# First context loaded by rows with a root on ScalarE, and routing started earlier in a gated cross-attention block

**Profile.** The page is one execution under the profiler, slowest core; times in us unless marked ns, Lnnn a source line. Parts: engine busy times, 40 slices in busy tenths (PEclk is TensorE's granted clock), DMA queues, the critical chain, the costliest instruction groups (busy, mean ns, idle before and its releaser), DMA issues.

```text
span 176.2 us, 3537 instructions; the slowest of 8 cores (175.2 to 176.2 us)
## 1 busy us (share of the span) xinstructions
PE 168.3 (95%) x1320; PEld 142.8 (81%) x1320; DVE 106.9 (61%) x260; ACT 107.0 (61%) x233; POOL 73.7 (42%) x90
## 2 busy tenths in 40 slices
PE   6899999999999999999999899999979999999983
PEld 6768879967776777788677679769979999999982
DVE  0689753433756564345574773536599898985552
ACT  3174587465996597874565482646856876733440
POOL 2387857711899969996073341153300000000000
PEclk9999999999999999999999999999999999999999
DMA  4998430076001940000000000199996000000001
GB/s 122 222 275 327 111 136 0 0 222 280 6 2 48 292 166 4 0 0 0 4 0 0 0 6 0 44 280 308 285 326 272 0 4 0 0 4 0 2 2 52
DMA packets 3699, 16.74 MB, mean 95 GB/s; under 512 B 552, under 2 KB 1000, under 8 KB 2914
## 3 DMA queue, kind: packets, MB, share of 16 engines
q1 hardware_dynamic: 3672, 16.50, 29.9%
q10 hardware_dynamic: 10, 0.02, 0.1%
HBM read 16.29 MB, written 0.23 MB: 94 GB/s over the span
## 4 chain that ended last, share of the span: by engine, by line
PE 74%; ACT 7%; DVE 5%; POOL 5%; issue 4%; DMA 3%; POOLq 1%; DVEq 0%
PE bank L418 15%; PE bank L420 14%; PE bank L419 14%; PE bank L554 6%; PE bank L597 6%; PE bank L571 6%; PE bank L470 3%; PE bank L479 3%; PE bank L462 3%; DMA ctx_raw<-in_ctx 3%; POOL w_l L1441 2%; ACT prob L851 1%; POOL wo_l L1384 1%; ACT w_h L879 1%; PE bank L433 1%
## 5 line engine op out<-in xcount | busy, mean ns | idle before, releaser
L1095 DVE TENSOR_REDUCE nmax<-bank 112x1 f32<-112x487 f32 x32 | 19.8, 659 | 21.1 <-PE bank L554 21.1
L1404 POOL TENSOR_SCALAR prob<-prob,rinv 112x487 f32<-112x487 f32 x32 | 21.6, 686 | 24.3 <-DVE rinv L1102 24.3
L851 ACT ACTIVATE prob<-bank,nmax 112x487 f32<-112x487 f32 x32 | 21.0, 662 | 11.7 <-DVE nmax L1095 11.6
L419 PE MATMUL bank<-xnT_h,w_l 128*128 128x224 f32 (+1 forms) x94 | 25.7, 273 | 0.0
L418 PE MATMUL bank<-xnT_h,w_h 128*128 128x224 f32 (+1 forms) x94 | 25.7, 273 | 0.0
L420 PE MATMUL bank<-xnT_l,w_h 128*128 128x224 f32 (+1 forms) x94 | 25.7, 273 | 0.0
L1441 POOL TENSOR_TENSOR w_l<-raw,w_h 128x360 fp32r<-128x360 f32 x24 | 22.4, 958 | 5.4 <-ACT w_h L879 5.3
L989 ACT ACTIVATE sl<-bank 128x224 f32<-128x224 f32 (+1 forms) x26 | 9.2, 356 | 18.0 <-PE bank L420 17.8
L420 PEld LDWEIGHTS bank<-xnT_l,w_h 128*128 128x128 f32 (+1 forms) x94 | 17.9, 190 | 0.0
L419 PEld LDWEIGHTS bank<-xnT_h,w_l 128*128 128x128 f32 (+1 forms) x94 | 17.8, 189 | 0.0
L418 PEld LDWEIGHTS bank<-xnT_h,w_h 128*128 128x128 f32 (+1 forms) x94 | 17.8, 189 | 0.0
(11 more groups left out here) (142 smaller groups left out, 413.4 us busy)
## 6 DMA issues: line engine op xcount, KB each, us to landing
raw<-in_experts SPq DMA_DIRECT2D x5, 1392.0 KB, 8.9
raw<-in_experts SPq DMA_DIRECT2D x5, 768.0 KB, 10.8
wq<-in_wq SPq DMA_DIRECT2D x1, 1024.0 KB, 10.3
raw<-in_wv SPq DMA_DIRECT2D x2, 512.0 KB, 11.0
raw<-in_wo SPq DMA_DIRECT2D x2, 512.0 KB, 5.6
raw<-in_wk SPq DMA_DIRECT2D x3, 256.0 KB, 6.7
ctx_raw<-in_ctx SPq DMA_DIRECT2D x2, 360.0 KB
raw<-in_wk_first SPq DMA_DIRECT2D x1, 288.0 KB, 4.6
```

Of the source, the lines that this page charges most:

```text
L419: pe.matmul(out_ap, s_lo, m_hi, start=False, stop=False)
L851: act.activation(prob[:, n % 4, 0:SK], score_banks(b, j)[u][0:L, 0:SK], ACT.Exp, bias=nmax[:, n:n + 1], accum_out=rsum[:, n:n + 1]).then_i ...
L1095: dve.tensor_reduce(nmax[:, n:n + 1], score_banks(b, j)[u][0:L, 0:SK], AX.X, ALU.max, negate=True).then_inc(maxed, 1)
L1404: pool.tensor_scalar(prob[:, n % 4, 0:SK], prob[:, n % 4, 0:SK], rinv[:, n:n + 1], 1.0, ALU.mult, ALU.mult).then_inc(normed, 1)
```

**Starting point.**

| | us |
|---|---|
| median of 3 runs | 178.17 (178.08 to 178.29) |
| the profiled execution | 178.03 |
| its span on the slowest core | 176.2 |
| TensorE matmul busy | 168.3 (95%) |
| VectorE busy | 106.9 (61%) |
| ScalarE busy | 107.0 (61%) |
| GpSimd busy | 73.7 (42%) |
| granted TensorE clock, all slices | full |

**Reference program.**

```python
def ref(x, ctx, g_xattn, g_ffn, Wq, Wkv, Wo, ln1_w, ln1_b, ln2_w, ln2_b, gate_w, experts...):
    lat = (x - mean(x)) / sqrt(var(x) + 1e-5)              # per row, 112 rows a batch
    xn = layernorm(ctx, ln1_w, ln1_b)                      # 375 rows a batch, width 256
    ln = layernorm(lat, ln2_w, ln2_b)
    q = ln @ Wq
    k, v = split(concat([xn, ln]) @ Wkv)                   # 487 keys, 16 heads of 64
    x = x + tanh(g_xattn) * softmax(q k^T * scale) v @ Wo
    y = layernorm(x)
    scores = softmax(y @ gate_w.T)                         # 4 experts, top 2, weights normalised
    y = sum_e comb[e] * (silu(y @ eg.T) * (y @ eu.T)) @ ed.T + shared expert
    return x + tanh(g_ffn) * y
```

**Modification.** The first context is loaded in three transfers, one for each of the three rows that a partition holds, and each row's statistics wait only for their transfer. The reciprocal root of the first context's and the first latents' variances is a square root on ScalarE and a reciprocal on VectorE (it was an addition on VectorE and a power on GpSimd; the second batch keeps these). ScalarE's exponential and tanh are first called after the fourth key copy. The identity products ahead of the first rows are 13, not 17. The second loop turn carries no expert piece, and the others are spread over the later turns. ScalarE copies the second tokens before an expert piece, and VectorE does the first two routing steps before the first units' low part.

```diff
-WARM = (17, 3)
+WARM = (13, 3)
...
-        EARLY = [[], [(1, 0)], [(1, 1)], [(1, 2)], [(1, 3), (1, 4)], [(1, 5), (0, 0)],
-                 [(0, 1), (0, 2)], [(0, 3)]]
+        EARLY = [[], [], [(1, 0)], [(1, 1)], [(1, 2), (1, 3)], [(1, 4), (1, 5)],
+                 [(0, 0), (0, 1)], [(0, 2), (0, 3)]]
...
-            load_ctx(0, 0, SR - ODD)
+            for r in range(CT):
+                sp.dma_start(ctx_raw[0:SR - ODD, 0, r, :],
+                             ctx_in[0, 0:CT * (SR - ODD), :].rearrange("(p r) d -> p r d", r=CT)
+                             [:, r, :]).then_inc(ctx_row[r], 16)
             load_x(0)
...
-            act.activation(unread[:, :], neghalf[:, 0:1], ACT.Exp)
-            act.wait_ge(wk_in[0], 16)
-            act.activation(tgate[:, :], gates, ACT.Tanh).then_inc(tanh_done, 1)
+            act.activation(unread[:, :], eps[:, 0:1], ACT.Sqrt)
+            act.wait_ge(c_aggr, CT)
+            act.activation(ve[:, 0, 0:CT], mv[:, 0, 0:CT, 1], ACT.Sqrt, bias=eps[0:SR, 0:1]
+                           ).then_inc(c_root, 1)
+            act.wait_ge(x_aggr, 1)
+            act.activation(ve[0:L, 0, CT:CT + 1], mv[0:L, 0, CT, 1:2], ACT.Sqrt,
+                           bias=eps[0:L, 1:2], scale=1 + EPS).then_inc(x_root, 1)
             key_weights_hi(0)
...
                 keys_hi(0, j)
                 if j == 2:
                     value_weights_hi(0)
+                if j == 3:
+                    act.activation(unread[:, :], neghalf[:, 0:1], ACT.Exp)
+                    act.activation(tgate[:, :], gates, ACT.Tanh).then_inc(tanh_done, 1)
...
             silu_rows(0)
+            tokens_hi(1)
             early_expert_hi(0, IN_LOOP)
-            tokens_hi(1)
             silu_rows(1)
...
+            def first_context_rstd():
+                dve.wait_ge(c_root, 1)
+                dve.reciprocal(rstd[:, 0, 0:CT], ve[:, 0, 0:CT]).then_inc(c_rstd, 1)
+
+            def first_latent_rstd():
+                dve.wait_ge(x_root, 1)
+                dve.reciprocal(rstd[lat, 0, CT:CT + 1], ve[lat, 0, CT:CT + 1]).then_inc(x_rstd, 1)
...
             def context_stats(b, r):
-                dve.wait_ge(ctx_loaded[b], 32)
+                if b == 0:
+                    dve.wait_ge(ctx_row[r], 16)
+                    dve.wait_ge(ctx_loaded[0], 16)
+                else:
+                    dve.wait_ge(ctx_loaded[1], 32)
                 dve.bn_stats(st[:, b, r, :], ctx_raw[:, b, r, :]).then_inc(c_stats, 1)
...
             for r in range(CT):
                 context_stats(0, r)
-            context_var(0)
-            context_eps(0)
+                if r > 0:
+                    context_var(0, r - 1)
+            context_var(0, CT - 1)
             latent_stats(0)
+            first_context_rstd()
             for r in range(CT):
                 context_norm(0, r)
+                if r == 0:
+                    latent_var(0)
+            first_latent_rstd()
             latent_norm(0)
...
             multiply_rows(0)
             multiply_rows(1)
+            for i in range(2):
+                route_step(i)
             token_units_lo(0)
...
                     units_lo(n - 1)
-                    for i in range(ROUTED):
+                    for i in range(2, ROUTED):
                         route_step(i)
...
-            context_rstd(0)
-            latent_rstd(0)
             pool.wait_ge(context_done, CT)
```

More of the change, by code:

```diff
@@ L103, in flamingo_block @@
         neghalf = sb(life, "neghalf", [P, CT])
+        eps = sb(life, "eps", [P, 2])
         unread = sb(life, "unread", [P, 1])
@@ L235, in flamingo_block @@
         ctx_loaded = [sem(f"ctx_loaded{b}") for b in range(B)]
+        ctx_row = [sem(f"ctx_row{r}") for r in range(CT)]
         wk_in = [sem(f"wk_in{i}") for i in range(KPARTS)]
@@ L244, in flamingo_block @@
         c_stats, c_aggr, c_var, c_rstd = map(sem, ("c_stats", "c_aggr", "c_var", "c_rstd"))
+        c_root, x_root = map(sem, ("c_root", "x_root"))
         ctx_turned = sem("ctx_turned")
@@ L626, in keep_clock @@
                     pe.matmul(bV[:, 0:P], ident[:, :], ident[:, :], start=True, stop=True)
-            pe.wait_ge(const_set, 6)
+            pe.wait_ge(const_set, 8)
             keep_clock(WARM[0])
@@ L873, in _ @@
                           .rearrange("(p r) d -> p r d", r=CT)).then_inc(ctx_loaded[0], 16)
-            act.wait_ge(const_set, 6)
+            act.wait_ge(const_set, 8)
             def early_expert_hi(e, i):
@@ L1014, in latent_stats, with latent_var, latent_eps @@
                 dve.bn_stats(st[lat, b, CT, :], x1[:, b, :]).then_inc(x_stats, 1)
+            def latent_var(b):
                 dve.wait_ge(x_stats, b + 1)
                 dve.bn_aggr(mv[lat, b, CT, :], st[lat, b, CT, :]).then_inc(x_aggr, 1)
+            def first_context_rstd():
[4 more added lines that the diff above has]
+                dve.reciprocal(rstd[lat, 0, CT:CT + 1], ve[lat, 0, CT:CT + 1]).then_inc(x_rstd, 1)
+            def latent_eps(b):
                 dve.wait_ge(x_aggr, b + 1)
@@ L1027, in context_stats, with context_var @@
             def context_stats(b, r):
-                dve.wait_ge(ctx_loaded[b], 32)
-                dve.bn_stats(st[:, b, r, :], ctx_raw[:, b, r, :]).then_inc(c_stats, 1)
[L1031 to L1035, removed]
+                if b == 0:
[3 more added lines that the diff above has]
+                    dve.wait_ge(ctx_loaded[1], 32)
+                dve.bn_stats(st[:, b, r, :], ctx_raw[:, b, r, :]).then_inc(c_stats, 1)
+            def context_var(b, r):
+                dve.wait_ge(c_stats, CT * b + r + 1)
+                dve.bn_aggr(mv[:, b, r, :], st[:, b, r, :]).then_inc(c_aggr, 1)
             def context_eps(b):
-                dve.wait_ge(c_aggr, b + 1)
+                dve.wait_ge(c_aggr, CT * (b + 1))
                 dve.tensor_scalar(ve[:, b, 0:CT], mv[:, b, 0:CT, 1], EPS, None, ALU.add
@@ L1167, in _ @@
                 context_stats(1, r)
-            context_var(1)
+            for r in range(CT):
+                context_var(1, r)
             context_eps(1)
             latent_stats(1)
+            latent_var(1)
+            latent_eps(1)
             for r in range(CT):
@@ L1362, in _ @@
             pool.memset(neghalf[:, :], -0.5).then_inc(const_set, 1)
+            pool.memset(eps[:, 0:1], EPS).then_inc(const_set, 1)
+            pool.memset(eps[:, 1:2], EPS * EPS).then_inc(const_set, 1)
             pool.memset(euler[:, :, :], math.e).then_inc(const_set, 1)
@@ L1370, in _ @@
                                ).then_inc(const_set, 1)
-            pool.wait_ge(const_set, 6)
+            pool.wait_ge(const_set, 8)
             def power(dst, src, n, done):
@@ L1378, in context_rstd @@
             def context_rstd(b):
-                pool.wait_ge(c_var, b + 1)
+                pool.wait_ge(c_var, b)
                 power(rstd[:, b, 0:CT], ve[:, b, 0:CT], CT, c_rstd)
@@ L1386, in latent_rstd @@
             def latent_rstd(b):
-                pool.wait_ge(x_var, b + 1)
+                pool.wait_ge(x_var, b)
                 power(rstd[0:L, b, CT:CT + 1], ve[0:L, b, CT:CT + 1], 1, x_rstd)
```

**Predicted.** TensorE was taken as the bound, so gains count only where it waited: 178.17 - 1.0 (start) + 0.2 (table load) - 0.3 (second turn) - 1.1 (routing) = 176.0 us, 175.9 us with the tokens' copy; range 175.0 to 177.2 us.

**After the run.** Change in run time: -1.5%.

The kernel after took 175.45 us (175.15 to 175.71, 4 runs) against 178.12 us of the kernel before in the same runs: a ratio of 0.9851, with a 95% interval of 0.9831 to 0.987. It is 2.7 us faster. The profiled execution's span on the slowest core went from 176.2 to 173.9 us.

A forecast was written before the change was run, and what follows sets the result against it.

The forecast's parts named there:

- the routing: Behind the attention: with logits ready before the first hidden units, GpSimd's power runs ahead of VectorE; 1.1 us back.
- the loop: Second loop turn: TensorE's 0.3 us wait on GpSimd's normalisation, behind both expert pieces, goes.
- The start: Up to the first keys: row-wise statistics and a short ScalarE and VectorE root leave about 1.0 us of gain.
- all three large terms: Forecast gains of about 1.0 us at the start, 0.3 us in the second loop turn, 1.1 us in the routing.
- TensorE's listed waits of 0.8 and 0.3 us: Routing: TensorE waited 0.8 us on the last units and some 0.3 us on the next; 1.1 us claimed back.
- the moved table load: Exponential's table load, 1.28 us, moved between two key copies, mostly into ScalarE's idle time; 0.2 us counted lost.
- the engines that carry it are shared by all rows, so I take 0.3 us: First context load: last row issued up to 0.9 us later, but counted as landing only 0.3 us later.
- the work behind the landing: Start: last row's statistics and the short root estimated at 1.3 us behind the last row, against 2.56 us before.
- The weights behind it land when they did: Start: weights loaded behind the context arrive unchanged, and TensorE's later waits on them have slack; no loss counted.
- its strongest way to be slower: Third row 1.0 us late, first weights late, table load holding key copies; start loses 2 us: 178.8 us; slower 0.03.
- The earlier copy of the second tokens: ScalarE's second-token copy moved earlier may give a little more, taking the forecast from 176.0 to 175.9 us.

**Why the prediction was right, and which of its terms were not.**

The prediction was 175.9 us with a range of 175.0 to 177.2 us, and 175.45 us was measured. The direction held, and so did the places and the mechanisms of the routing and of the loop. The start failed in its transfers, and all three large terms were mis-sized: the start gave 0.6 us less than forecast, the loop and the routing 0.9 us more. That the total came out within 0.5 us is in part luck.

**The main cause: VectorE no longer waits for GpSimd's power in the routing.** The power, GpSimd's exponential of the routing, now runs ahead, because VectorE gives it the logits earlier. The prediction gave 1.1 us to it, from TensorE's listed waits of 0.8 and 0.3 us; 1.8 us were measured. The kernel before with only the first two routing steps ahead took 176.18 us against 178.02 us. With the same steps early but GpSimd's power held back until VectorE was near it, the kernel took 177.8 us against 177.98 us, and VectorE stood 1.91 us again. So two thirds of the whole gain is this one wait. The term was too small because the list of waits doesn't add up to what TensorE lost. TensorE's timeline in the kernel before:

```profile
127.50 0.27 PE L420 MATMUL bank<-xnT_l,w_h 128*128 128x224 f32 x1
128.56 0.37 PE L760 MATMUL bank<-w_h,h_h 128*112 128x256 f32 x1 [0.79 <-DVE h_h L1307]
128.77 0.28 PE L762 MATMUL bank<-w_l,h_h 128*112 128x256 f32 x1
128.89 0.28 PE L760 MATMUL bank<-w_h,h_h 128*112 128x256 f32 x1
```

The products follow each other every 0.12 us although each is recorded with 0.28 us. The product at 128.56 us starts 1.06 us after the one ahead, so 0.94 us was lost and not the 0.79 us that is counted from the recorded end, and its successor comes another 0.09 us late (0.21 us apart, not 0.12 us). The second wait was listed with 0.3 us and cost 0.55 us in the same way. A third, of 0.16 us, at 133.12 us was not listed at all:

```profile
132.94 0.27 PE L420 MATMUL bank<-xnT_l,w_h 128*128 128x224 f32 x1
133.12 0.37 PE L418 MATMUL bank<-w_h,h_h 128*112 128x256 f32 x1
133.33 0.28 PE L419 MATMUL bank<-w_h,h_l 128*112 128x256 f32 x1
```

Together 0.94 + 0.09 + 0.55 + 0.16 = 1.74 us. The stretch behind the attention gave 1.75 us on the mean of the cores. VectorE's own idle time of 1.84 us would have been the better estimate: behind the routing it worked without a pause, and nearly the whole of its delay reached TensorE.

**The second loop turn.** Taking the expert piece out of the loop's second turn was predicted to give 0.3 us, from one listed wait of TensorE for GpSimd's normalisation. The new list of expert pieces alone gave 0.57 us (177.45 against 178.02 us). The mechanism was right, and the size was off for the same reason: two heads were late one behind the other, and one wait was listed.

**The start.** Loading the first context by rows and taking its root on ScalarE was predicted to give 1.0 us, less 0.2 us for the moved table load; the first key product came 0.19 us earlier on the mean of the cores. The step that failed is "the engines that carry it are shared by all rows, so I take 0.3 us" for the later landing. On the mean of the cores VectorE could begin with the whole context at 4.89 us before, and with its last row at 5.88 us after: 1.0 us, not 0.3 us (5.50 us, still 0.6 us later, in the profile of the run that had the same row loads and the old root). Nor was it only the later issue. The first row had landed by 3.04 us on every core and the second by 3.60 us on six of the eight, but the third, issued 0.9 us behind the first, landed between 5.54 and 6.54 us. Between 3.0 and 4.5 us the transfers moved 16 to 56 GB/s with the row loads, where they moved 136 to 289 GB/s before. Three transfers of whole partitions had no such gap (141 to 181 GB/s). With the context back in one transfer and the new root kept, the first key product came at 9.56 us, 0.35 us before the change as it was made, though the time (175.28 us) is the same within its interval.

What the prediction said of the work behind the landing came true: 1.3 us from the last row to the first normalisation were forecast, and 1.25 us were measured, where the kernel before took 2.56 us. Rows with GpSimd's power put back took 1.90 us (the kernel 175.93 us), and one transfer with the new root 1.94 us (175.28 us). So the root is worth some 0.6 us of it, and the statistics done before the last row is there give as much again. From the normalisation to the first key product it took 2.66 us before and takes 2.79 us now. The start adds up: 0.99 us lost to the landing, 1.31 us won behind it, 0.13 us lost behind the normalisation.

Most of those 0.13 us come from another transfer. On core 0 of the kernel after, the chain runs through the first key weights:

```profile
2.87 5.59 DMA raw<-in_wk_first
...
8.48 0.63 ACT wkv_hi L801
9.11 0.55 ACT kv_h L822
```

They landed at 8.46 us. On the mean of the cores they land at 7.77 us now and landed at 7.00 us before. The prediction had "The weights behind it land when they did", and that failed too; its strongest way to be slower named this. The chain runs through these weights on cores 0, 2 and 5. Only two of them lost by it: the first key product came 3.32 us after the first normalisation on core 0 and 2.92 us on core 2, and 2.67 or 2.68 us on the other six. That is 0.11 us on the mean of the eight.

**The table load.** The load of the exponential's tables in the middle of the key copies was predicted to lose 0.2 us; nothing was lost. From the first key product to the first scores it takes 25.84 us before and 25.87 us after on the mean of the cores. ScalarE was held for 1.5 us, and no wait of TensorE for its key copies appears.

**The earlier copy of the second tokens.** ScalarE's copy of these tokens ahead of an expert piece was predicted to give 0.1 us; nothing came. TensorE's wait of 0.2 us for the tokens' low part stands in both kernels. The transposed tokens were ready only when the expert piece that stood ahead of the copy had nearly ended.

The sum: 0.19 us from the start, 0.58 us from the loop and 1.75 us from the routing make 2.52 us by the traces, where 1.0 - 0.2 + 0.3 + 1.1 + 0.1 = 2.3 us was forecast.

**What to carry to other kernels.**

Where an engine waits in the middle of a serial chain that feeds a busy TensorE, take that engine's idle time as the bound of what can be won (1.84 us here, of which 1.75 us came), and read TensorE's loss from the spacing of its starts; the idle time behind recorded ends missed more than a third of it here. Hand a slow helper its input as soon as it exists, even if that puts two small operations ahead of more urgent ones: 0.4 us of VectorE moved forward took 1.8 us off the end. Splitting a first load so that work can begin on its parts moves the last part back. Compare the landing of the last part with the work that is overlapped. Here no split beat the single transfer: the first key product came at 9.91 us with rows, at 9.81 us with blocks of whole partitions and at 9.56 us with one transfer. The kernel's times (175.45, 175.28 and 175.28 us) are too near to each other to tell the three apart.

**What was not expected of the hardware.**

With three loads of 120 pieces of 1 KB each, the transfers nearly stood still (16 to 56 GB/s) for 1.5 us after the first of them had landed, on all eight cores. With the same bytes in pieces of 3 KB they did not, whether in one load or in three. The Trainium skill, "DMA: Bandwidth & Descriptors", section "Why small descriptors are slow (HBM only)", gives a fixed overhead of about 3 cycles a packet beside one cycle for each 32 bytes; for 1 KB that would be 3 cycles in 35, an estimate of 9%. The gap measured here is far larger, so something else made it. What that is stays open: the size of the pieces and the stride between them were changed together, and the same 1 KB pieces moved at 217 to 248 GB/s in the 1.0 us before the gap.

The identity products at the start did not run alike on all cores. There are 20 of them, each recorded as two matmuls. In the kernel before, on core 0 (duration in ns, min/median/max):

```profile
L626 PE MATMUL bank<-ident x40: 274/421/581, 1.5 to 9.6; 128*128 128x128 f32 x40
```

On core 5 the median of the same 40 was 275 ns, and the granted clock was 0.999 to 1.000 on both. The last of the first 34 ended anywhere from 7.03 to 8.51 us, which on four cores was later than the first transposes could have begun. On seven cores the first key product still came 2.61 us after the first normalisation, and on core 7 it came after 3.01 us: 0.05 us on the mean. How much of the start came from taking four of them away was not measured alone.
